# Attention: high and low columns of the row maxima on GpSimd, and another order of steps in a period

### Which function is being tuned?

```python
B, S, D, H, HD = 2, 512, 512, 32, 16
q = rotary((x @ wq).reshape(B, S, H, HD))
k = rotary((x @ wk).reshape(B, S, H, HD))
v = (x @ wv).reshape(B, S, H, HD)
scores = einsum('bqhd,bkhd->bhqk', q, k) / sqrt(HD)
scores = where(causal, scores, finfo.min)
probs = softmax(scores, axis=-1)
out = einsum('bhqk,bkhd->bqhd', probs, v).reshape(B, S, D) @ wo
x = x + layernorm(out)
```

### Which lines change?

The two small operations that fill max_row leave VectorE's list and enter GpSimd's, at the place of the pair's last ONE, with the same waits. ROUND begins four steps later than it did, and some steps change places: ONE 2,1 comes after PLACE 1, ONE 2,0 is the last tile of its pair in place of ONE 2,2, and ONE 3,3 comes ahead of TWO 1,2. STACK 1 stays where it was, third in the list.

```diff
-        ROUND = [(TWO, -2, 2, 0), (PV, -1, 1, 0), (ONE, 1, 2, 1), (TWO, -2, 3, 0), (PLACE, 0, 0, 0), (ONE, 1, 0, 2),
-                 (ONE, 1, 1, 0), (TWO, -1, 3, 1), (PV, -1, 2, 0), (TWO, 0, 0, 2), (ONE, 2, 1, 1), (ONE, 2, 3, 0),
-                 (PLACE, 1, 0, 0), (ONE, 2, 0, 2), (PV, -1, 3, 0), (ONE, 2, 2, 1), (TWO, 1, 0, 0), (TURN, 0, 0, 0),
-                 (FLIP, -1, 0, 2), (TWO, 0, 1, 1), (TWO, 1, 1, 0), (PV, 0, 0, 0), (TWO, 1, 2, 1), (ONE, 3, 3, 2),
-                 (TURN, 0, 1, 0)]
+        ROUND = [(PLACE, 0, 0, 0), (ONE, 1, 0, 2), (ONE, 1, 1, 0), (TWO, -1, 3, 1), (PV, -1, 2, 0), (TWO, 0, 0, 2),
+                 (ONE, 2, 3, 0), (PLACE, 1, 0, 0), (ONE, 2, 1, 1), (PV, -1, 3, 0), (ONE, 2, 2, 2), (TWO, 1, 0, 0),
+                 (ONE, 2, 0, 1), (TURN, 0, 0, 0), (FLIP, -1, 0, 2), (TWO, 0, 1, 1), (TWO, 1, 1, 0), (PV, 0, 0, 0),
+                 (ONE, 3, 3, 2), (TWO, 1, 2, 1), (TURN, 0, 1, 0), (TWO, 0, 2, 0), (PV, 0, 1, 0), (ONE, 3, 2, 1),
+                 (TWO, 0, 3, 0)]
         AT_W = (8, 18)
...
                 elif e[0] == FLIP and 3 <= e[1] < 3 + KD:
                     split_wo(e[1] - 3)
+                elif e[0] == ONE and e[2] == tiles_of[e[:2]][-1]:
+                    g = e[1]
+                    pool.wait_ge(sem("row_max"), all_of(ONE, [g]))
+                    if g:
+                        pool.wait_ge(sem("placed"), g)
+                    rows = max_row[:, :, :].rearrange("p i (h r) -> p i h r", h=2)
+                    link(nc.gpsimd.tensor_copy(rows[:, :, :, 0], negmax[:, g, :, :]))
+                    nc.gpsimd.tensor_tensor(rows[:, :, :, 1], negmax[:, g, :, :], rows[:, :, :, 0].bitcast(F32), ALU.subtract).then_inc(sem("max_row"), 1)
                 elif e[0] == TWO:
...
                                             negate=True).then_inc(sem("row_max"), 1)
-                    if i == tiles_of[ONE, g][-1]:
-                        dve.wait_ge(sem("row_max"), all_of(ONE, [g]))
-                        if g:
-                            dve.wait_ge(sem("placed"), g)
-                        rows = max_row[:, :, :].rearrange("p i (h r) -> p i h r", h=2)
-                        link(nc.vector.tensor_copy(rows[:, :, :, 0], negmax[:, g, :, :]))
-                        nc.vector.tensor_tensor(rows[:, :, :, 1], negmax[:, g, :, :], rows[:, :, :, 0].bitcast(F32),
-                                                ALU.subtract).then_inc(sem("max_row"), 1)
```

### What does the profiler show before the change?

The page is one execution under the profiler, slowest core; times in us unless marked ns, Lnnn a source line. Parts: engine busy times, 40 slices in busy tenths (PEclk is TensorE's granted clock), DMA queues, the critical chain, the costliest instruction groups (busy, mean ns, idle before and its releaser), DMA issues.

```text
span 785.0 us, 13023 instructions
## 1 busy us (share of the span) xinstructions
PE 735.5 (94%) x4471; PEld 543.5 (69%) x4471; DVE 519.7 (66%) x1138; ACT 396.3 (50%) x698; POOL 453.9 (58%) x657
## 2 busy tenths in 40 slices
PE   8999899999999887889998999999999999999995
PEld 7888555555554565668777777877777777688884
DVE  6644677777876268789959785788978665820124
ACT  5311487788887454333333544544454553653411
POOL 4633233453353224855756976968897695894833
PEclk9999699999999989989999999999999999999999
DMA  9004845565660021554764443634353331243301
GB/s 331 8 1 128 265 137 178 180 189 189 189 239 2 0 104 50 192 189 152 228 214 127 138 143 94 183 114 139 97 179 110 87 99 41 68 148 81 98 1 53
DMA packets 57025, 101.39 MB, mean 129 GB/s; under 512 B 13696, under 2 KB 17280, under 8 KB 54784
## 3 DMA queue, kind: packets, MB, share of 16 engines
q1 hardware_dynamic: 53552, 82.14, 34.1%
q0 software_dynamic: 2304, 16.78, 5.8%
q10 hardware_dynamic: 1104, 1.64, 0.8%
HBM read 74.58 MB, written 27.00 MB: 129 GB/s over the span
## 4 chain that ended last, share of the span: by engine, by line
PE 60%; DVE 16%; POOL 10%; issue 4%; ACT 4%; DMA 4%; SPq 1%; ACTq 1%; DVEq 0%; POOLq 0%
PE psum L1657 19%; PE psum L1677 11%; PE psum L1501 6%; PE psum L1771 4%; PE psum L1557 4%; PE psum L1760 4%; PE psum L1477 2%; POOL wgu_lo L857 2%; POOL rstd L837 1%; PE psum L1708 1%; POOL h_lo L862 1%; DMA xt_lo<-turned 1%; PE psum L1561 1%; DVE bnst L1204 1%; POOL wd_lo L857 1%
## 5 line engine op out<-in xcount | busy, mean ns | idle before, releaser
L1657 PE MATMUL psum<-xt_hi,wgu_hi 128*128 128x512 f32 (+1 forms) x352 | 141.1, 401 | 1.5 <-DVE hf L1265 1.5
L1657 PE MATMUL psum<-xt_hi,wgu_lo 128*128 128x512 f32 (+1 forms) x352 | 139.6, 397 | 0.0
L1657 PE MATMUL psum<-xt_lo,wgu_hi 128*128 128x512 f32 (+1 forms) x352 | 138.9, 394 | 0.0
L857 POOL TENSOR_TENSOR wgu_lo<-raw,wgu_hi 128x512 fp32r<-128x512 f32 (+1 forms) x88 | 116.4, 1327 | 23.9 <-ACT wgu_hi L1035 23.2
L1417 DVE TENSOR_REDUCE negmax<-psum 128x2 f32<-128x512 f32 (+3 forms) x128 | 98.9, 820 | 35.5 <-PE psum L1561 35.2
L905 POOL TENSOR_SCALAR_AFFINE_SELECT probs<-probs 128x256 f32<-128x256 f32 x128 | 51.8, 410 | 106.8 <-ACT probs L1092 105.8
L1092 ACT ACTIVATE probs<-psum 128x1024 f32<-128x1024 f32 (+3 forms) x128 | 87.7, 704 | 31.7 <-PE psum L1760 29.4
L1035 ACT ACTIVATE wgu_hi<-raw 128x512 fp32r<-128x512 f32 (+1 forms) x88 | 54.3, 617 | 62.7 <-PE psum L1657 33.9
L857 POOL TENSOR_TENSOR wd_lo<-raw,wd_hi 128x512 fp32r<-128x512 f32 (+1 forms) x44 | 59.2, 1350 | 41.9 <-ACT wd_hi L1042 41.9
L1265 DVE TENSOR_TENSOR hf<-sg,psum 128x512 f32<-128x512 f32 (+1 forms) x44 | 30.0, 681 | 78.0 <-PE psum L1657 59.7
L1657 PEld LDWEIGHTS psum<-xt_hi,wgu_hi 128*128 128x128 f32 (+1 forms) x352 | 65.8, 187 | 16.6 <-issue 2.4
(11 more groups left out here) (220 smaller groups left out, 1550.4 us busy)
## 6 DMA issues: line engine op xcount, KB each, us to landing
raw<-full SPq DMA_DIRECT2D x60, 256.0 KB, 2.7
raw<-in_gu_t SPq DMA_DIRECT2D x40, 256.0 KB, 3.0
stage_w<-in_w SPq DMA_DIRECT2D x30, 256.0 KB, 3.0
full<-stage_w SPq DMA_DIRECT2D x30, 256.0 KB, 2.8
xt_hi<-turned POOLq DMA_DIRECT2D x7, 1024.0 KB, 5.3
xt_lo<-turned POOLq DMA_DIRECT2D x7, 1024.0 KB, 7.6
turned<-w_hi SPq DMA_DIRECT2D x52, 128.0 KB, 3.3
turned<-w_lo SPq DMA_DIRECT2D x26, 128.0 KB, 2.4
```

What stands on the lines that cost most here:

```text
L857: nc.gpsimd.tensor_tensor(lo, src, hi.bitcast(F32), ALU.subtract).then_inc(sem("w_lo"), 1)
L1657: ins = nc.tensor.matmul(bank[q % 3][0:n, :], (wgu_hi, wgu_lo)[hi_w][:, q % 4, k, 0:n], XT[hi_x][:, k, ch * 512:ch * 512 + 512], start=ite ...
```

### How long did it take before?

| | |
|---|---|
| median of 3 runs | 783.82 us |
| the profiled execution, its own time | 787.04 us |
| its span | 785.0 us |
| PE busy | 735.5 us (94%) |
| VectorE (DVE) busy | 519.7 us (66%) |
| ScalarE (ACT) busy | 396.3 us (50%) |
| GpSimd (POOL) busy | 453.9 us (58%) |
| granted TensorE clock, mean | 0.978 of full speed |
| 84 to 96 us: PE, DVE busy of 12; clock | 10.89, 9.71; 0.54 |
| last PLACE of the attention begins | 254.1 us |

### What did the forecast say?

The prediction took TensorE to bound the attention. A start 4.7 us later less 2.5 us gained from the new order made about +2 us, so 786 us, with a range of 780.5 to 791 us.

### Did it help?

Run time went up by 0.64%.

The changed kernel takes 790.52 us (median of 12 runs, 786.25 to 795.46) beside 785.77 us before (12 runs, 782.99 to 788.71). The ratio is 1.0064 with a 95% interval of 1.0039 to 1.009: slower by about 5.0 us (0.0064 x 785.77), which is inside 1%; the two medians lie 4.75 us apart. The profiled execution took 793.92 us, one of the slower of its kernel, so its trace shows more of the cost than the median does.

What follows compares the result with a forecast made beforehand.

Steps and rivals of the forecast that it cites:

- The start: Ahead of the first PLACE: GpSimd's columns wait behind STACK 1's loads until 90.55 us, so PLACE comes 4.7 us later.
- The gain of the new order: In TensorE's weight-load waits for masks and maxima: separating a pair's maxima from its masks regains 2 to 3 of 10.6 us.
- TensorE has nothing else ahead of it, and all that follows shifts: At the first PLACE: TensorE has no other work to do first, so the 4.7 us delay moves everything after it.
- The rival, masks held up by the wait for the maxima in each period: In GpSimd's list: 0.3 us in each of 16 periods, 4.8 us more, giving 793 us; slower by over 1%: 0.11.

### Why the time lies near the top of the range, and the term that was missing

The main cause of the slowdown is that GpSimd works its list in order, and the wait at STACK 1 stands in it ahead of the first pair's columns. At a STACK step GpSimd waits until blocks of q and k have been stored to DRAM, and then issues the two loads that bring them back. In the kernel before VectorE wrote these columns past that wait, and the first PLACE (TensorE's turning of the columns) began at 86.5 us; in the changed kernel it began at 91.2 us. With STACK 1 alone moved behind the columns of the second pair, and everything else as changed, the kernel took 784.21 us, 0.9965 of the kernel before, in place of 1.0064.

- **The start: right.** The prediction read 9.63 us of GpSimd idle ahead of two loads whose issue ends at 90.55 us, and put the first PLACE at 91.2 us, 4.7 us late. It came at 91.22 us. That GpSimd's small operations take 200 and 214 ns and not 240 changes nothing.
- **The gain of the new order: about the right size, from another place.** The prediction took 2 to 3 us of it out of 10.6 us in which TensorE's weight loads waited for masks (7.2 us) and for maxima (3.4 us) between 90 and 250 us. From the first PLACE to the last the kernel before takes 167.6 us; with the new order alone it took 165.5, and with the new order, the columns on GpSimd and STACK 1 moved, 165.4. By the ratios that is 1.3 us for the order alone, not clear of zero, and 2.7 us for the other, clear of it. But with the new order alone those two waits did not shrink: 6.6 us for masks and 6.0 us for maxima, 12.6 us together. What went from the list is 15.6 us in which the weight loads of TWO waited for ScalarE's exp; 13.2 us in which those of ONE waited for VectorE's scaling of finished heads (0.9 us before) came in. So the mechanism named for the gain isn't what the trace shows, and that the size fits is luck; which of the new waits count wasn't isolated. It isn't VectorE's relief that pays: with the old order and the columns on GpSimd the same stretch took 168.5 us.
- **"TensorE has nothing else ahead of it, and all that follows shifts": here a term was missing.** The prediction took a delay to be passed on one for one. In the profiled execution of the changed kernel a second wait came with it: TensorE stood 2.1 us for the load of STACK 2 (0.4 us before), and then ran at half the clock from 132 to beyond 138 us; the two periods around it took 25.7 us in place of 21.8. With nothing changed but that the first pair's columns came 3.6 us later, the old kernel lost 7.1 us (interval 4.6 to 9.7), and the trace of its slowest execution showed the same wait (1.8 us) and the same fall of the clock. With the load of STACK 2 issued half a period earlier in the changed kernel, wait and low clock were gone, and the kernel stood 2.2 us above the kernel before, which is the prediction's own sum, +4.7 - 2.5. The missing term is thus some 2.8 us of the median, with intervals that still overlap a little, and 4.7 us of the profiled execution.
- **It doesn't come each time.** With the old order and the columns on GpSimd the first PLACE came at 91.4 us, as late as in the changed kernel. Its profiled execution had no wait for the load of STACK 2 and passed the delay on nearly one for one: the first PLACE 4.8 us late, the last 5.8 us. Its median still lies 7.7 us (interval 5.7 to 9.8) above the kernel before, and no trace shows what the other executions lost. In four traces with such a wait (the kernel before, the changed one, the one with VectorE's columns held back, and the one with VectorE writing the first two pairs) TensorE reached the step 10.1 to 10.2 us after the issue of the second load, whether the start was late or not. The wait is what the load took beyond that: 12.1 and 11.9 us in the two with the long wait, 10.5 and 10.4 us in the two with 0.4 us. So the late start didn't use up the slack; the load took longer, in two of the three late traces that issue it at its old place.
- **The forecast of 786 us and the measured 790.52 us.** The forecast stood on 783.82 us for the kernel before, the median of 3 runs; 12 runs put it at 785.77 us. Of the 4.5 us between the two numbers 2.0 us are this starting value and 2.5 us about the missing term. The time lies 0.5 us inside the upper end of the range, 791 us, with a change of about +5 us where +2 was forecast; the range held by little.
- **Why it is larger in the profile than in the median.** Of the 12 executions of the changed kernel seven lie between 786.25 and 790.53 us and five between 793.92 and 795.46 us; the profiled one is of the upper five. Their mean granted clock is 0.967 to 0.971, that of the lower seven 0.972 to 0.980. That the lower ones escape the wait for STACK 2 fits, but only one execution has a trace. The kernel before, too, spreads from 782.90 us at a mean clock of 0.982 to 791.61 us at 0.971 over 29 executions on one chip, so low clock elsewhere is a rival that isn't excluded.
- **The rival, masks held up by the wait for the maxima in each period: small.** The longest wait of PV, the step that multiplies by v, for a mask grew from 0.9 to 1.4 us. In the new order a period of the list of steps is 10.77 us with the columns on VectorE and 10.93 to 10.94 us with them on GpSimd, 0.16 us and not 0.3; from the first PLACE to the last the two came out alike (165.5 and 165.4 us).

The sum for the profiled execution: +4.7 (start) - 2.2 (order, 167.6 - 165.4) + 4.7 (STACK 2 and the clock) = +7.2 us, and the span grew by 792.2 - 785.0 = 7.2 us. So close a fit is partly chance: with VectorE writing the first two pairs the profiled span was 5.4 us above the kernel before, and all but 1.0 us of that came behind the attention.

What stays open: with VectorE writing the columns of the first two pairs and everything else as changed, the ratio was 1.001 (0.9985 to 1.0035), and with STACK 1 moved instead it was 0.9965 (0.9942 to 0.9987). Both bring the first PLACE back, and the difference of 3.5 us is between two chips, with intervals that barely overlap. The first of them still waited 0.4 us for the load of STACK 2, the other didn't; more wasn't tried. Why the load of STACK 2 took 12.1 us in place of 10.5 wasn't isolated either.

### What carries over to other kernels?

When work moves to an engine with idle time, walk that engine's list from the top and look at what it will stand behind, above all waits for a DMA that stand ahead of the first use; a share of busy time over the span (58% here) doesn't show them. Such an item may go a few steps later at no cost, as the STACK 1 load did here, issued 1.4 us later. A delay of a few microseconds isn't always only passed on: look at which loads had little slack before (a wait of 0.4 us for STACK 2 was the sign), since one late landing can cost the wait and, as in two traces here, a stretch at half clock behind it.

### What did the runs show of the hardware that wasn't expected?

- A single idle stretch of TensorE of 2.1 us, from 128.0 us on, after full clock since 102 us, was followed by a granted clock of 0.50 (1.2 GHz) from 132 us to beyond 138 us. Where the idle time fell away, the same work took 4.7 us less: more than half of the cost was the clock and not the wait.
- Such a stretch isn't always followed by a fall. Later, in the feed-forward layer, TensorE stands idle 2.98 us ahead of the same matmul in two traces. In the kernel before the granted clock fell behind it; in the kernel with VectorE's first columns held back it stayed at 1.00. The first two lines are the kernel before, the others the second kernel (in the lines of stretches the third number from the end is the clock):

```profile
332.58 0.50 PE L1636 MATMUL psum<-side_d 128*128 128x512 f32 x1 [2.98 <-DVE raw L1257]
334.00:338.00 4.00, 4.00 (x13) 3.10 (x12) 1.91 (x4) 1.64 (x3) 2.52 (x2) 0.57 0.89 286
...
342.43 0.50 PE L1638 MATMUL psum<-side_d 128*128 128x512 f32 x1 [2.98 <-DVE raw L1257]
344.00:348.00 4.00, 4.00 (x21) 3.32 (x20) 2.79 (x8) 2.62 (x6) 2.53 (x2) 1.00 0.85 270
```

- The same load of 1 MB from DRAM took 7.2 us when it went out at 113.55 us, 10.5 us in the kernel before and 12.1 us in the changed kernel (from issue to landing). In the changed kernel the load of the output weights went out at 115.94 us, ahead of it, and eight stores at 121.23 us, in its midst, and the DMA engines' share stood at 0.96 to 1.04 from 122 to 130 us; the early load was in before the stores began. In the kernel before, the same neighbours stood at nearly the same distances (112.22 and 117.70 us, the load itself at 114.00 us), so their order alone doesn't explain 12.1 against 10.5 us.
